# Expert layers: three-part fp32r products for the second product of every expert and for both products of the shared expert

### What is the reference?

```python
# layer 0
h = jax.nn.relu(jnp.einsum('ecd,edf->ecf', ein, W1))
eout = jnp.einsum('ecf,efd->ecd', h, W2)
...
# layer 2
hpre = jnp.einsum('th,ehf->tef', x, W1) + b1
act = jax.nn.silu(hpre)
y = jnp.einsum('tef,efh->teh', act, W2) + b2
out = jnp.einsum('te,teh->th', cw, y)
shared = jax.nn.silu(x @ Ws1 + bs1) @ Ws2 + bs2
out = out + SHARED_SCALE * shared
```

### Which lines change?

Every number of an fp32 operand is divided into a leading fp32r part and an fp32r rest, and a product becomes three fp32r products that add up in PSUM: lead by lead, lead by rest, rest by lead. This is done to the second product of all experts and to both products of the shared expert; the experts' first product stays fp32. GpSimd divides the weights (a copy and a subtraction of 128 x 2048 for each expert's second matrix, two of each for the shared expert). ScalarE makes the leading parts of activations. VectorE makes the rests, but GpSimd does so for the shared expert's first group. In the shared expert, `rise` and `fall` of a group now alternate chunk by chunk, and what was the waiting of `fall` for all eight chunks is now a wait for each. In the dispatch block of layer 2 expert 0 is loaded at the start; expert 1's second matrix comes after the rows have been turned, since the rows' buffer now lies in it.

```diff
@@ router block @@
             if shared:
-                shared.rise(pe, 0)
-            pe.wait_ge(*chosen(1))
-            ...
-                shared.fall(pe, 0)
+                shared.products(pe, 0, count_choices)
...
+        if shared:
+            @block.gpsimd
+            def _(pool):
+                shared.rest_x(pool, nc.gpsimd, 0)
+                shared.split_weights(pool)
+                shared.rest(pool, nc.gpsimd, 0)
+                pool.wait_ge(*shared.h_rest(FC))
@@ dispatch block @@
+            if shared:
+                shared.finish(pool)
+            split_first(pool)
             pool.wait_ge(*sent(16 * top * NT))
...
-            load(sp, 1, 1)
-            if not shared:
+            if shared:
+                load(sp, 0, 0)
+                load(sp, 1, 1, with_w2=False)
+            else:
+                load(sp, 1, 1)
                 load(sp, 0, 0)
...
             if shared:
-                shared.finish(sp)
-                load(sp, 0, 0)
+                sp.wait_ge(*turned(parts))
+                load_w2(sp, 1, 1)
...
                 with dve.Fori(1, NG) as g:
+                    shared.rest_x(dve, nc.vector, g)
+                    shared.rest(dve, nc.vector, g)
                     shared.add(dve, g)
@@ shared expert @@
+    def split_weights(self, pool):
+        nc, lead_put = self.c.nc, self.c.sig("w_lead_put")
+        pool.wait_ge(*self.w_in(64))
+        for n, (w, lead, rest) in enumerate(((self.w1, self.lead1, self.rest1), (self.w2, self.lead2, self.rest2))):
+            nc.gpsimd.tensor_copy(lead, w).then_inc(lead_put.sem, 1)
+            pool.wait_ge(*lead_put(n + 1))
+            nc.gpsimd.tensor_tensor(rest, w, lead.bitcast(F32), ALU.subtract).then_inc(self.w_rest.sem, 1)
+
+    def lead_x(self, act, g):
+        act.wait_ge(*self.h_done(FC * g))
+        self.c.nc.scalar.copy(self.xh[:], self.c.xT[:, :, ds(g * GROUP, GROUP)]).then_inc(self.x_lead.sem, 1)
+
+    def rest_x(self, eng, nc_eng, g):
+        eng.wait_ge(*self.x_lead(g + 1))
+        nc_eng.tensor_tensor(self.xl[:], self.c.xT[:, :, ds(g * GROUP, GROUP)], self.xh[:].bitcast(F32), ALU.subtract
+                             ).then_inc(self.x_rest.sem, 1)
+
+    def rise(self, pe, g, f):
+        nc, c = self.c.nc, self.c
+        pe.wait_ge(*self.h_put(FC * g + max(f - 1, 0)))
+        for n, (w, x) in enumerate(((self.lead1, self.xh), (self.lead1, self.xl), (self.rest1, self.xh))):
             for k in range(KD):
-                ins = nc.tensor.matmul(c.ps[:, f % 2, :], self.w1[:, k, f * P:(f + 1) * P],
-                                       c.xT[:, k, ds(g * GROUP, GROUP)], start=(k == 0), stop=(k == KD - 1))
+                ins = nc.tensor.matmul(c.ps[:, f % 2, :], w[:, k, f * P:(f + 1) * P], x[:, k],
+                                       start=(n == 0 and k == 0), stop=(n == 2 and k == KD - 1))
+        ins.then_inc(self.h_done.sem, 1)
+
+    def fall(self, pe, g, f):
         nc, c = self.c.nc, self.c
-        pe.wait_ge(*self.h_put(FC * g + FC))
+        pe.wait_ge(*self.h_lead(FC * g + f + 1))
+        pe.wait_ge(*self.h_rest(FC * g + f + 1))
+        for tt in range(TPG):
+            for n, (h, w) in enumerate(((self.hh, self.lead2), (self.hh, self.rest2), (self.hl, self.lead2))):
+                ins = nc.tensor.matmul(c.ps[:, 2 + tt, 0:D], h[:, f % self.RING, tt * P:(tt + 1) * P], w[:, f],
+                                       start=False, stop=(f == FC - 1 and n == 2))
+            if f == FC - 1:
+                ins.then_inc(self.y_done.sem, 1)
+
+    def products(self, pe, g, between=None):
+        nc, c = self.c.nc, self.c
+        if between:
+            pe.wait_ge(*self.w_rest(2))
+        pe.wait_ge(*self.x_rest(g + 1))
         pe.wait_ge(*self.y_added(TPG * g))
         for tt in range(TPG):
...
+            nc.tensor.matmul(c.ps[:, 2 + tt, 0:D], c.ones[0:1, :], self.b2[:], start=True, stop=False)
+        for f in range(FC + self.LAG):
+            if f < FC:
+                self.rise(pe, g, f)
+            if f == FC // 2 and between:
+                between()
+            if f >= self.LAG:
+                self.fall(pe, g, f - self.LAG)
@@ experts block @@
+        def split(pool, e):
+            par = e % 2
+            pool.wait_ge(*w_in[par](16 * loads * (e // 2 + 1)))
+            nc.gpsimd.tensor_copy(w2_lead[:, par], w2[:, par]).then_inc(w_lead.sem, 1)
+            pool.wait_ge(*w_lead(e + 1))
+            nc.gpsimd.tensor_tensor(w2_rest[:, par], w2[:, par], w2_lead[:, par].bitcast(F32), ALU.subtract
+                                    ).then_inc(w_rest.sem, 1)
...
                 pe.wait_ge(*y_put(n))
-                for f in range(FC):
-                    pe.wait_ge(*h_put(FC * n + f + 1))
-                    ins = nc.tensor.matmul(c.ps[:, 4, 0:D], h[:, f], w2[:, par, f], start=(f == 0),
-                                           stop=(f == FC - 1))
+                pe.wait_ge(*w_rest(2 * pair + par + 1))
+                for half in range(CHUNKS):
+                    pe.wait_ge(*h_lead(CHUNKS * n + half + 1))
+                    for a, (hp, wp) in enumerate(((hh, w2_lead), (hh, w2_rest), (hl, w2_lead))):
+                        if a == 2:
+                            pe.wait_ge(*h_rest(CHUNKS * n + half + 1))
+                        for f in range(half * PC, half * PC + PC):
+                            ins = nc.tensor.matmul(c.ps[:, 4, 0:D], hp[:, f], wp[:, par, f], start=(a == 0 and f == 0),
+                                                   stop=(a == 2 and f == FC - 1))
                 ins.then_inc(y_done.sem, 1)
...
             def activate(n, par, pair):
+                if first:
+                    for half in range(CHUNKS):
+                        act.wait_ge(*h_done(CHUNKS * n + half + 1))
+                        nc.scalar.activation(hh[:, half * PC:(half + 1) * PC].rearrange("p f t -> p (f t)"),
+                                             c.ps[:, half, :], ACT.Relu).then_inc(h_lead.sem, 1)
+                    return
...
+                    if f % PC == PC - 1:
+                        act.wait_ge(*h_put(FC * n + f + 1))
+                        nc.scalar.copy(hh[:, f + 1 - PC:f + 1], h[:, f + 1 - PC:f + 1]).then_inc(h_lead.sem, 1)
...
             def put_out(n, par, pair):
                 y = tile_of(n).rearrange("p k t -> p (k t)")
+                for half in range(CHUNKS):
+                    at = slice(half * PC, (half + 1) * PC)
+                    dve.wait_ge(*h_lead(CHUNKS * n + half + 1))
+                    if first:
+                        ins = nc.vector.scalar_tensor_tensor(
+                            hl[:, at].rearrange("p f t -> p (f t)"), c.ps[:, half, :], 0.0,
+                            hh[:, at].rearrange("p f t -> p (f t)").bitcast(F32), ALU.max, ALU.subtract)
+                    else:
+                        ins = nc.vector.tensor_tensor(hl[:, at], h[:, at], hh[:, at].bitcast(F32), ALU.subtract)
+                    ins.then_inc(h_rest.sem, 1)
...
         def _(pool):
+            for e in range(1, E):
+                split(pool, e)
             pool.wait_ge(*out_stored(16 * tiles))
```

More of the change, by code:

```diff
@@ L1091, in _, with count_choices @@
             logits_on_pe(c, pe, wr, lgT, E, made, copied, lg_bank=6)
-            if shared:
-                shared.rise(pe, 0)
-            pe.wait_ge(*chosen(1))
[L1096 to L1100, removed]
-                shared.fall(pe, 0)
+            def count_choices():
+                pe.wait_ge(*chosen(1))
+                flat = hot[:, top - 1].rearrange("p t e -> p (t e)")
+                nc.tensor.matmul(c.ps[:, 7, 0:NT * E], upto[:], flat, start=True, stop=True)
+                nc.tensor.matmul(c.ps[:, 7, NT * E:2 * NT * E], c.ones[:], flat, start=True, stop=True
+                                 ).then_inc(counted.sem, 1)
+            if shared:
+                shared.products(pe, 0, count_choices)
+            else:
+                count_choices()
         @block.scalar
         def _(act):
+            if shared:
+                shared.lead_x(act, 0)
             for g in range(NG):
@@ L1195, in softmax_router, with dispatch_phase @@
         sgn.spent(1)
+    if shared:
+        shared.weights_spent()
 def tile_count(top):
     return top * T // P + E - 1
-def dispatch_phase(c, tag, top, slots, passed, xgT, load, shared=None):
+def dispatch_phase(c, tag, top, slots, passed, xgT, xg, load, load_w2, split_first, shared=None):
     nc, ctx = c.nc, ExitStack()
@@ L1214, in dispatch_phase @@
     with ctx:
-        xg = c.sb("di_rows", [P, 2, PART, D], ctx=ctx)
         block = ctx.enter_context(nc.Block(no_gpsimd_drain=True))
@@ L1245, in _ @@
                 with pe.Fori(1, NG) as g:
-                    shared.rise(pe, g)
-                    shared.fall(pe, g)
+                    shared.products(pe, g)
             with pe.Fori(0, parts // 2) as i:
@@ L1261, in _ @@
                 with act.Fori(1, NG) as g:
+                    shared.lead_x(act, g)
```

(125 more changed lines are left out.)

4 lines of the change are left out of this document (removed).

### What did one profiled run look like?

The page is one execution under the profiler, slowest core; times in us unless marked ns, Lnnn a source line. Parts: engine busy times, 40 slices in busy tenths (PEclk is TensorE's granted clock), DMA queues, the critical chain, the costliest instruction groups (busy, mean ns, idle before and its releaser), DMA issues. The chain is left out here.

```text
span 2826.5 us, 42520 instructions
## 1 busy us (share of the span) xinstructions
PE 2316.2 (82%) x13268; PEld 1681.4 (59%) x13269; DVE 1278.6 (45%) x2878; ACT 1062.9 (38%) x2493; POOL 605.3 (21%) x584
## 2 busy tenths in 40 slices
PE   2997397569798898799797898998999189839998
PEld 1664397334465674356485565567999156518887
DVE  3564200579665417856522565200000346565554
ACT  0464132324354523345531465213444036523332
POOL 0000201127411325612142100310000410024343
PEclk9899598779799899879798799998999579969999
DMA  6660332010000000000001762213230276100001
GB/s 205 130 126 3 134 139 94 22 37 0 23 0 12 23 1 15 22 0 0 12 1 35 141 122 55 73 41 126 82 113 19 85 142 131 31 19 23 22 22 36
DMA packets 115117, 163.73 MB, mean 58 GB/s; under 512 B 14315, under 2 KB 102110, under 8 KB 109886
## 3 DMA queue, kind: packets, MB, share of 16 engines
q1 hardware_dynamic: 109078, 148.68, 20.2%
q0 software_dynamic: 4608, 12.59, 1.4%
q10 hardware_dynamic: 1320, 1.03, 0.2%
HBM read 114.57 MB, written 47.32 MB: 57 GB/s over the span
## 5 line engine op out<-in xcount | busy, mean ns | idle before, releaser
L932 DVE TENSOR_REDUCE xa_mx<-ps 128x2 f32<-128x512 f32 x384 | 247.3, 686 | 97.1 <-PE ps L597 95.8
L791 ACT ACTIVATE xn_tok<-ps 128x512 f32<-128x512 f32 x384 | 210.6, 601 | 52.1 <-PE ps L605 50.3
L1441 PE MATMUL ps<-ex_tiles,ex_w 128*128 x1792 | 213.9, 279 | 7.3 <-issue 3.8
L1441 PEld LDWEIGHTS ps<-ex_tiles,ex_w 128*128 128x128 f32 x1792 | 213.3, 195 | 10.9 <-issue 8.1
L1447 PE MATMUL ps<-ex_w,ex_h 128*128 128x256 f32 x896 | 202.7, 379 | 0.0
L597 PE MATMUL ps<-xa_ks,xa_qs 48*128 48x256 f32 (+1 forms) x768 | 164.9, 335 | 34.0 <-DVE xa_mx L932 12.8
L1447 PEld LDWEIGHTS ps<-ex_w,ex_h 128*128 128x128 f32 x896 | 166.0, 190 | 20.2
L1965 PE MATMUL ps<-lo_w,lp_hs 128*128 128x512 f32 x384 | 173.8, 603 | 4.7 <-ACT lp_hs L2009 2.8
L597 PEld LDWEIGHTS ps<-xa_ks,xa_qs 48*128 48x128 f32 (+1 forms) x768 | 112.9, 202 | 104.4 <-DVE xa_mx L932 51.1
L1461 ACT ACTIVATE ex_h<-ps,ex_b 128x128 f32<-128x128 f32 x296 | 108.8, 367 | 152.6 <-PE ps L1441 132.4
L571 PE MATMUL ps<-ctx_T,xa_wk 128*128 128x256 f32 x192 | 60.3, 468 | 117.0 <-DVE xa_wq L905 102.1
(11 more groups left out here) (331 smaller groups left out, 5165.8 us busy)
## 6 DMA issues: line engine op xcount, KB each, us to landing
xa_ks<-x_keys SPq DMA_DIRECT2D x144, 128.0 KB
xa_qs<-x_queries SPq DMA_DIRECT2D x144, 128.0 KB, 4.2
ex_w<-in_L0f_w_dram SPq DMA_DIRECT2D x16, 1024.0 KB, 6.8
ex_w<-in_L2f_w_dram SPq DMA_DIRECT2D x16, 1024.0 KB, 6.5
x_keys<-xa_khl SPq DMA_DIRECT2D x24, 512.0 KB, 5.3
x_queries<-xa_qhl SPq DMA_DIRECT2D x24, 512.0 KB, 2.9
di_rows<-rows_in SPq DMA_DIRECT2D x16, 512.0 KB, 3.9
rows_out<-ex_tiles SPq DMA_DIRECT2D x62, 128.0 KB, 1.7
```

Source lines behind the costliest of these rows:

```text
L791: nc.scalar.activation(pT[:, h % SLOTS].rearrange("p k q -> p (k q)"), c.ps[:, S_BANK + (HEADS * b + n) % 3], ACT.Exp).then_inc(exped.sem, 1)
L932: nc.vector.tensor_reduce(mx[:, half, :, col], c.ps[:, M_BANK + h % 2].rearrange("p (t n) -> p t n", t=2), AX_X, ALU.max).then_inc(max_put ...
L1441: ins = nc.tensor.matmul(c.ps[:, f % 4, 0:P], w1[:, par, k, f * P:(f + 1) * P], tile_of(n)[:, k], start=(k == 0), stop=(k == KD - 1))
```

### How fast was the old version?

| | before |
|---|---|
| time, median of 3 | 2827.75 us (2823.23 to 2835.58) |
| the profiled execution's own time | 2828.3 us |
| its span | 2826.5 us |
| PE busy | 2316.2 us, 82% of the span |
| DVE / ACT / POOL busy | 45% / 38% / 21% of the span |
| L1441, first product of the experts | 213.9 us busy, 1792 records |
| L1447, second product of the experts | 202.7 us busy, 896 records |
| L1312 and L1324, products of the shared expert | 128 and 256 records |

### What did the forecast say?

TensorE's pace of products was taken as the bound. Gains of 31, 19 and 4 us (54 together) less losses of 6, 8 and 10 made 30 us less: 2798 us, range 2775 to 2815.

### What happened to the run time?

Change in run time: +0.44%.

The kernel became slower: 2842.34 us (median of 17 runs, 2823.9 to 2853.9) against 2828.28 us before (17 runs). The ratio is 1.0044, 95% interval 1.0025 to 1.0064, so 7 to 18 us were lost where 30 were to be gained. The profiled execution took 2833.45 us, 9 us under the median of its runs, while that of before (2828.3 us) lies at its median, so the traces show less of the loss than the medians do.

The account below looks back on a forecast made before the run.

Parts of the forecast that it names:

- The collision: Experts block: VectorE's subtraction, 0.68 us alone, up to 2.42 beside GpSimd's; with layer 0's possible weight waits, 10 us lost.
- some 10 us late: Shared expert, group 0: GpSimd divides both shared matrices first, so TensorE starts some 10 us later; 6 us lost.
- the new waits of the later groups: Shared expert: each later group waits about 2.5 us more on VectorE's adds and the rest of x; 8 us lost.
- the sum: Whole kernel: gains of 54 us together, less losses of 6, 8 and 10 us, make 30 us less.
- The early load of expert 0: Start of layer 2's experts: loading expert 0 early takes away about 4 us of waiting.
- The pace of the parts: Three fp32r parts replace each fp32 product: 31 us gained in the experts' 56 tiles, 19 us in the shared expert.
- GpSimd's time for a division: Weights of 128 x 2048: about 5 us for the subtraction, 7 us with the copy.
- The way to the slower side: Experts: GpSimd's dividing exposed at each expert, 7 us and a held VectorE 16 times over; about 2840 us.

### Why was the prediction wrong?

**The main cause.** The forecast was 30 us faster; the kernel lost 7 to 18. GpSimd now subtracts each expert's weights in one instruction of 4.5 to 5.0 us, reading SBUF, and holds up VectorE's subtraction of the activations, whose operands both lie in SBUF: up to 4.28 us instead of 0.69. In layer 2 TensorE stood still for 16.1 us in 7 waits, and its granted clock fell from 0.99 to 0.96 over the stage, which cost another 9.2 us (25.1 us that the stage regained when the waits were cut by 15.9); 7.2 of them can be seen in the first products behind the four longest waits, 4.88 to 6.02 us instead of 3.74. With GpSimd's subtraction cut into eight pieces the waits fell to 0.2 us, layer 2's experts from 275.8 to 250.7 us, and the kernel to 2820.1 us, ratio 0.9975 (0.995 to 1.0001) to the kernel before. With VectorE reading one operand from PSUM, so that its rest is another number, and GpSimd left as it was, the kernel took 2811.63 us, ratio 0.9944 (0.992 to 0.9969). The hold is one up to the other's end: the held subtraction ended 0.55 us behind GpSimd's. And it needs VectorE's second SBUF operand: with one PSUM operand the longest of 74 took 694 ns.

**The collision was seen, and sized far too low.** The prediction took a held VectorE subtraction from a row with a maximum of 2.42 us and made it "over 1 us late" per expert, 10 us in both layers with everything. That row's 2.42 us belong to a subtraction that began at 935.37 us, 0.47 us behind a GpSimd subtraction of 2.34 us, and ended 0.55 us behind it: the trace before already showed a hold up to the other's end. The new GpSimd instructions are twice as long, so 0.6 to 3.1 us were exposed at a time, 2.3 in the mean. The prediction also spread the cost over 16 experts, while layer 0's subtraction reads PSUM and lost nothing; the diff shows that operand. Seven collisions cost 25.1 us with their clock, in place of the 10.

**What idle time does to the clock was left out.** The prediction let the shared expert's first group start some 10 us late, counted as 6, and priced the new waits of the later groups at their own length, 8 us. TensorE idled there for 9.2 and 7.8 us, near enough. But the granted clock between the start of layer 2 and its first expert tile fell from 0.92 to 0.80, with two products of 512 columns in 0.85 us behind each wait instead of 0.47, at a granted clock of 0.53 behind the first (1770.1 to 1780.0 us) and 0.52 behind the second (1804.0 to 1814.0 us). With these waits filled by products that nothing reads, the clock was 0.92 again and the stretch took 168.9 us instead of 180.4, and the kernel was level with the one before (ratio 1.0005, 0.9976 to 1.0034). This term, 11.5 us here and 9 us in layer 2's experts, was nowhere in the sum. In layer 2's experts the granted clock was 0.61 over the 6.3 us behind 3.1 us of idle time, against 1.00 in the undisturbed tile.

**The switch from expert to expert came into the open.** It was not in the sum either. Before, the last value that a tile waits for was ready 2.9 us before its last product had run, so products still ran while one expert gave way to the next. Now it is ready 0.9 us before, with only four fp32r products, 0.48 us, behind the last wait. That the loop's end and the reading of the next expert's tile numbers take the time of a switch is the author's estimate; no row shows them. The switches cost 6.0 us in layer 0 and 8.3 in layer 2, where the trace before shows no wait. With 1.28 us of products that nothing reads behind every tile (and GpSimd's subtraction in pieces; one run) these waits went to 0 and 0.8 us, so here the work queued ahead hid the switch.

**The early load of expert 0 gained nothing.** 4 us were counted for it. TensorE's wait of 3.5 us at the start of layer 2's experts was put down to the load before; after the change the load had long landed and 3.6 us of issue remained, as 3.8 us stand at the start of layer 0's experts. So the time seems to belong to the block's beginning; no run tried that by itself.

**What was right.** The pace of the parts: a tile takes 6.49 us instead of 7.02, so 37 tiles gain 19.6 us. Less 8.3 us of switches this is 11.3, and the stage with the collisions taken out is 11.5 us under that of before. GpSimd's time for a division, 7 us forecast, was 1.89 + 4.5 to 5.0 us, and no expert waited for its weights. With layer 0 alone changed the kernel was faster, ratio 0.9978. The way to the slower side that the prediction named, dividing exposed at each expert, happened in layer 2 only, by the hold on VectorE and not by late weights; that its 2840 us lie close to the 2842 measured is luck.

**The sum.** The collisions cost 15.1 us more than was counted for them, the clock in the shared expert's stretch 11.5, the switches 14.3, and the early load gave 4 us less: 45 us in all, against the 37 to 48 us between forecast and measurement. In layer 2's experts alone the terms close: 19.6 us won by the parts, 8.3 lost to switches and 25.1 to collisions make 13.8 us more, and 13.6 were measured.

### What carries over to other kernels?

Before giving GpSimd long elementwise work beside a VectorE instruction on TensorE's path, look at the operands: where GpSimd reads SBUF and VectorE takes two operands from it, VectorE here stood until 0.55 us behind the GpSimd instruction's end, up to 4.28 us instead of 0.69, so cut that instruction into pieces (TensorE's waits went from 16.1 to 0.2 us) or let VectorE read one operand from PSUM (none of 74 took over 694 ns). Price a new wait of TensorE with what the clock loses behind it, here another half to two thirds of the wait (9.2 us on 16.1, 11.5 on 17.0). When products get shorter, ask what their length used to hide: here it was the switch of experts, whose waits of 5.9 and 8.3 us went to 0 and 0.8 with 1.28 us of products queued behind every tile.

### What was not expected of the hardware?

- GpSimd's copy of 128 x 2048 holds VectorE as well: with the subtraction in pieces, the longest VectorE subtraction was still 1.76 us beside a copy of 1.89 us, and ended 0.55 us behind it.
- Cutting the subtraction made GpSimd's busy time in layer 2's experts grow from 46.8 to 58.1 us and the stage shorter by 25.1 us.
- Adding 38 products to a stretch made it 11.5 us shorter, at a granted clock of 0.92 instead of 0.80.
